# Reordering TensorE's output turns, logits and halves in the ramp of a routed feed-forward kernel

**Trace summary.** How to read it: one execution, slowest core, us unless ns; L and a number is a source line. 1 busy time by engine, 2 the same in 40 slices (tenths; PEclk the granted TensorE clock), 3 DMA queues, 4 the chain that set the end, 5 groups by cost and what they waited for, 6 DMA issues and landing times.

```text
span 231.6 us, 8045 instructions
## 1 busy us (share of the span) xinstructions
PE 219.3 (95%) x3514; PEld 122.5 (53%) x3514; DVE 147.5 (64%) x440; ACT 119.9 (52%) x132; POOL 34.3 (15%) x33
## 2 busy tenths in 40 slices
PE   3999999998999999999899999999999989999991
PEld 2897775453765545545544644554554725434330
DVE  2432889995699897589619892689639830770002
ACT  3537675345426523753357433734373427767662
POOL 2502203002402300140002400240012202000000
PEclk9999999999999999999999999999999999999997
DMA  6999999995970998699779999899974404485877
GB/s 166 378 413 323 345 406 404 413 360 204 366 245 3 358 367 319 237 364 376 299 267 328 368 383 334 294 353 369 349 294 184 178 8 183 185 339 207 345 287 277
DMA packets 19811, 68.76 MB, mean 297 GB/s; under 512 B 2430, under 2 KB 2944, under 8 KB 19776
## 3 DMA queue, kind: packets, MB, share of 16 engines
q1 hardware_dynamic: 19480, 68.17, 79.1%
q10 hardware_dynamic: 296, 0.07, 0.1%
HBM read 34.68 MB, written 33.55 MB: 295 GB/s over the span
## 4 chain that ended last, share of the span: by engine, by line
PE 84%; DVE 8%; ACT 2%; issue 2%; DMA 1%; ACTq 1%; DVEq 0%
PE out_ps L666 36%; PE p_ps L560 19%; PE p_ps L666 5%; PE p_ps L606 4%; DVE xT_sb L414 4%; PE p_ps L614 3%; PE p_ps L577 3%; PE p_ps L571 2%; PE p_ps L588 2%; PE out_ps L668 2%; DMA scores<-in_L_cond_b_dram 1%; PE out_ps L672 1%; ACT out_sb L304 1%; PE p_ps L594 1%; DVE out_sb L541 1%
## 5 line engine op out<-in xcount | busy, mean ns | idle before, releaser
L672 PE MATMUL out_ps<-x_sb,aT_own 64*64 64x512 f32 x228 | 106.2, 595 | 0.7 <-issue 0.7
L666 PE MATMUL out_ps<-x_sb,aT_own 64*64 64x512 f32 x228 | 105.9, 594 | 0.7 <-ACT out_sb L304 0.6
L304 ACT ACTIVATE out_sb<-out_ps,out_bias,w_sum 128x1024 f32<-128x1024 f32 (+1 forms) x57 | 65.8, 1194 | 47.4 <-PE out_ps L672 47.3
L668 PE MATMUL out_ps<-experts_sb,sT_sb 64*64 64x512 f32 x192 | 89.4, 598 | 0.0
L670 PE MATMUL out_ps<-experts_sb,sT_sb 64*64 64x512 f32 x192 | 89.4, 598 | 0.0
L414 DVE STREAM_TRANSPOSE xT_sb<-x_sb 128x1024 f32<-128x1024 f32 x56 | 64.8, 1214 | 23.5 <-DMA x_sb<-in_x_dram 23.5
L666 PEld LDWEIGHTS out_ps<-x_sb,aT_own 64*64 64x64 f32 x228 | 27.6, 133 | 54.8 <-issue 41.3
L560 PE MATMUL p_ps<-xT_sb,rT 32*64 32x256 f32 x1792 | 52.7, 377 | 1.8 <-issue 1.3
L560 PEld LDWEIGHTS p_ps<-xT_sb,rT 32*64 32x64 f32 x1792 | 40.2, 131 | 18.4 <-issue 12.6
L672 PEld LDWEIGHTS out_ps<-x_sb,aT_own 64*64 64x64 f32 x228 | 27.7, 132 | 2.1 <-issue 2.1
L251 POOL TENSOR_TENSOR z_halves<-z_halves 128x512 f32<-128x512 f32 x7 | 8.9, 1275 | 109.3 <-ACT z_halves L285 109.3
(11 more groups left out here) (111 smaller groups left out, 285.1 us busy)
## 6 DMA issues: line engine op xcount, KB each, us to landing
x_sb<-in_x_dram SPq DMA_DIRECT2D x64, 512.0 KB, 6.8
out_dram<-out_sb SPq DMA_DIRECT2D x62, 512.0 KB, 3.8
out_dram<-out_sb SPq DMA_DIRECT2D x4, 256.0 KB, 2.8
experts_sb<-n_L_ffn_expert_bias_dram SPq DMA_DIRECT2D x2, 256.0 KB, 13.6
out_sb<-L_ffn_router_weight_dram SPq DMA_DIRECT2D x1, 256.0 KB, 3.8
out_sb<-in_L_cond_weight_dram SPq DMA_DIRECT2D x4, 32.0 KB
out_sb<-in_cond_dram SPq DMA_DIRECT2D x1, 64.0 KB, 2.0
out_sb<-in_L_cond_W_dram SPq DMA_DIRECT2D x1, 64.0 KB
```

Of the source, the lines that this page charges most:

```text
L304: nc.scalar.activation(out_sb[:, j % OT, cols], out_bank(j)[:, cols], ACT.Identity, bias=out_bias[:, j % KEEP:j % KEEP + 1], scale=w_sum[: ...
L666: nc.tensor.matmul(into[low, to_a], aT_own[low, own, :], x_sb[low, s, to_a], start=first, stop=last)
L668: nc.tensor.matmul(into[low, to_b], sT[high, own_high, low], experts_sb[high, to_b], start=first, stop=last)
L672: done = nc.tensor.matmul(into[high, to_b], aT_own[high, own, :], x_sb[high, s, to_b], start=first, stop=last)
```

**Timings so far.**

- median of 3 runs: 231.15 us (230.95 to 233.53)
- profiled execution: time, span: 233.49 us, 231.6 us
- TensorE busy: 219.3 us (95%)
- VectorE busy: 147.5 us (64%)
- ScalarE busy: 119.9 us (52%)
- granted TensorE clock: 0.995
- chain that ended last: PE 84%, DVE 8%, ACT 2%, issue 2%
- ScalarE's eviction of an output tile (L304): 57 instructions, mean 1,194 ns

**Task.**

```python
# x: (128, 64, 1024), cond: (128, 128); all float32
h = gelu(cond @ W0 + b0); h = gelu(h @ W1 + b1)
att = softmax(h @ W2 + b2)                     # (128, 8)
agg_w = einsum('bk,koi->boi', att, weight)     # a 64x64 matrix for each b
agg_b = att @ bias_k
y = einsum('boi,bih->boh', agg_w, x) + agg_b[:, :, None]
flat = y.reshape(8192, 1024)
scores = softmax(flat @ router_weight.T + router_bias)   # 64 experts
topk_w, topk_idx = top_k(scores, 8)
w_dense = scatter(topk_w at topk_idx)          # (8192, 64)
out = x + (flat * topk_w.sum(-1) + w_dense @ expert_bias)
```

**Change tried.** Tile 6 of the first group (the seventh) is made in `p_high`, both its turns before `make_logits(2)`; tile 7 is made in the banks `even`, its first turn after the logits and its second between the two halves of the third group (index 2), whose first half now also waits until seven tiles are evicted. The waits for free banks are adapted. On VectorE the logits of group 3 are taken over (`begin(3)`) between the two halves of that group's transposition, not after them. ScalarE's order is not changed.

```diff
+        FIRST_HOME = [even, odd, even, odd, even, odd, p_high, even]
+
         def out_bank(j):
-            return TAIL_HOME[j - TAIL] if j >= TAIL else (even, odd)[j % 2]
+            return TAIL_HOME[j - TAIL] if j >= TAIL else FIRST_HOME[j] if j < GT else (even, odd)[j % 2]
...
             softmax(1)
             turn(2, 0)
             turn(2, 1)
-            for g in range(1, NG):
+            begin(2)
+            softmax(2)
+            turn(3, 0)
+            begin(3)
+            turn(3, 1)
+            softmax(3)
+            turn(4, 0)
+            turn(4, 1)
+            for g in range(3, NG):
                 begin(g + 1)
                 softmax(g + 1)
                 if g + 2 < NG:
...
+                    if g == 2:
+                        pe.wait_ge(out_kept, GT - 1)
                     if g >= 3:
                         pe.wait_ge(sT_kept, 2 * (g - 1))
...
-                    elif j >= 2:
+                    elif j in (GT - 1, GT):
+                        pe.wait_ge(out_kept, GT - 3 if j == GT - 1 else GT)
+                    elif j >= 2 and j != GT - 2:
                         pe.wait_ge(out_kept, j - 1)
...
             out_turn(0, 6, 0)
+            out_turn(0, 6, 1)
+            make_logits(2)
             out_turn(0, 7, 0)
-            make_logits(2)
-            out_turn(0, 6, 1)
+            make_half(2, 0)
             out_turn(0, 7, 1)
-            make_half(2, 0)
             make_half(2, 1)
-            pe.wait_ge(out_kept, GT)
+            pe.wait_ge(out_kept, GT - 2)
             make_sT(1)
             make_z(2)
             out_pair(1, 0)
```

**After the run.** The edit cost 1.3% of the run time.

The changed kernel takes 234.66 us (median of 22 runs, 232.34 to 237.19), against 231.59 us for the kernel before, measured as often. The ratio is 1.0126 (95% interval 1.0105 to 1.0148), which on 231.6 us is 2.9 us more. The forecast had 232.4 us in a range of 231.3 to 233.4: the side was right, the time lies outside. It started from 231.15 us, the median of three runs, which over 22 runs is 231.59 us.

A forecast was written before the change was run, and what follows sets the result against it. TensorE, busy 95% of the span, was taken to bound the kernel. Shares 2.0 us late, less the 0.49 us wait and about 0.3 us of gaps, left 1.2 us: 231.15 + 1.2 = 232.4 us, range 231.3 to 233.4.

The forecast's parts named there:

- The main cause: ScalarE evicts tile 7, delayed behind a 3.7 us half, before the third softmax's exponential, which ends 2.5 us late.
- the shares 2.0 us late: TensorE waits some 3 us and starts transposing the shares at 70.1 us instead of 68.09.
- all of TensorE's work behind the wait was counted at full clock: For TensorE's work after its wait for the shares, the forecast included no term for a slower clock.
- about 0.3 us of small gaps between share transposes and the outputs: Behind the wait for the shares, small TensorE gaps up to the outputs close, giving back about 0.3 us.
- The two waits to be removed: TensorE's waits before tile 6 (0.64 us, ScalarE's read-out) and the fourth group's half (0.49 us, logits take-over) both go.
- The rest stays to the end: Later stages show TensorE waiting for nothing, so the remaining 1.2 us delay lasts to the kernel's end.
- The price put on the other side, 229.8 us: If the late exponential is hidden under the second half and next tiles, only removed waits count: 1.3 us gained.

**Why the prediction was right in its side and wrong in its size.**

**The main cause was foreseen and is shown.** The changed order puts the second turn of the first group's last tile behind the first half of the third group, 3.7 us of TensorE work. ScalarE, whose order was not changed, evicts that tile before it does the third softmax's exponential. So the exponential ran at 63.86 us, though its input was ready at 59.24, and the shares came 3.1 us later than before, counted from a common event (as all times below that are set against the kernel before). With the exponential alone put ahead of that eviction, the kernel took 231.75 us instead of 234.66 (ratio to the kernel before 0.9998 instead of 1.0126). With nothing but that turn put between the two halves of the kernel before, the loss appeared in full (ratio 1.0153, interval 1.0070 to 1.0237).

**A term that was sized too small: the shares 2.0 us late.** The sum had the exponential ending at 64.9 us and the shares ready at 70.1; in the same count they came at 65.5 and 70.7. It left out small steps: the third group's first half started at 58.9 instead of 58.4, of which 0.23 us is a wait for the take-over of the logits, and the eviction began about 0.2 us after the product was done. The transposes of the shares started 2.8 us late. The sum also had the second half over at about 67 and then one wait of some 3 us; the half ended at 68.9, because 1.42 us of the standing fell in its middle, and the wait behind it was 1.96 us.

**The step that failed: all of TensorE's work behind the wait was counted at full clock.** The forecast put the clock at nothing and took off "about 0.3 us of small gaps between share transposes and the outputs". The gaps did close: with 14 extra transposes put into the wait, the stretch from the share transposes to the first output product took 1.90 us, against 2.27 in the kernel before. But in the changed kernel's profile TensorE had stood 1.42 and 1.96 us shortly before, its granted clock was 0.54 from 70 to 73 us, the 1.2 GHz level, and the stretch took 3.24 us; the first pass of that product took 0.73 us instead of 0.48. So the slow clock cost 1.6 us (3.24 - 1.90 and 0.73 - 0.48), and the stretch came out 1.2 us longer where 0.3 less had been forecast. With the 14 transposes the clock stayed at 1.00, the eight share transposes took 1.09 us instead of 1.60, and TensorE was 1.73 us earlier at the fourth group's half; the timed runs moved by 1.0 us (ratio 1.0081 instead of 1.0126, intervals just overlapping). That they move less than the profile fits with only about half of the changed kernel's executions losing the clock: ten of 22 had a mean granted clock over 0.993 and a median of 234.0 us, the other twelve 235.2. By the Trainium skill, "TensorE: Matmul & The Clock Gate", Part 1, TensorE's clock is gated to half rate when the engine has been idle and released again by activity. These traces agree: 0.54 after the two stands, 1.00 when the second of them is filled.

**The two waits to be removed were removed.** The 0.64 us in front of tile 6 and the 0.49 us in front of the fourth group's half are gone. The lag when that half starts was (81.51 + 0.99) - 79.05 = 3.45 us, where 1.2 us was forecast: 2.78 for the shares, plus 1.2 for the stretch behind them, less 0.49.

**"The rest stays to the end" held for most of it.** Of 3.45 us, 2.8 us were left at the end (233.4 + 0.99 against 231.6, 2.79 us), and 2.9 us by the ratio. Of the difference, 0.3 us is in two stands without a wait further on, 0.72 and 0.93 us before, 0.26 and 1.09 us after. That the two figures agree so well is in part luck, since both profiled executions were slower than the median of their kernel, 233.49 against 231.59 us and 235.27 against 234.66. Another 0.4 us of the miss is the start: the forecast was added to 231.15 us, and the kernel before has 231.59 over 22 runs.

**The price put on the other side, 229.8 us, was not simply there to be had.** It summed the removed waits. With the exponential early, the kernel took 231.75 us, no less than before, since TensorE stood 1.43 us in the middle of the second half, against 0.36 us in the kernel before. The forecast never looked at that stand; in the changed kernel it lies in front of the wait for the shares, and without it that wait would have been as much longer. With the tile's turn back ahead of both halves it grew to 2.00 us, the granted clock from 65 to 70 us fell to 0.66, and the kernel took 233.21 us; with the loads of four input tiles held back besides, the stand vanished and the kernel took 229.72 us (ratio to the kernel before 0.9938, 0.9910 to 0.9966).

**What to carry to other kernels.**

When a unit of work moves later on one engine, look in the programs of the other engines for what stands behind its consumer: an engine that runs in order hands the delay on to everything after it. Here one eviction, itself not urgent, held an exponential that the whole next group needed. Price a new wait on TensorE with the slow clock behind it, and see whether a short stand that no wait explains lies beneath: it comes to light when the wait is gone.

**What the runs showed of the hardware that was not expected.**

TensorE stood still with no wait of the program, in the ramp always at one place in the middle of the third group's second half, and what it waited for was its own next instructions. The page of the changed kernel has a queue for them:

```profile
q8 instruction: 28, 0.46, 0.8%
```

That is 28 packets of 16.4 KB in the whole execution, for the 7,134 instructions that the trace has for TensorE, weight loads and semaphores among them. By the Trainium skill, "Runtime: NRT & Kernel Launch", section "Instruction fetch mechanics", an engine's instructions come in blocks of 16 KiB, 256 instructions, over a DMA queue of its own, at a cost that is mostly hidden. Size and number of the packets agree (28 times 256 is 7,168).

The traces also have the time of every packet. The eight traces hold 14 stands without a wait, 0.26 to 2.24 us long. All of them stand between TensorE's 1,985th and 1,986th recorded instruction, or a whole multiple of 256 instructions further on, and all end 1.2 to 1.5 us after a packet of this queue has landed. At the place in question (us from the start of each span):

| kernel | packet landed | TensorE went on | stand |
|---|---|---|---|
| before | 64.78 | 66.18 | 0.36 |
| changed | 64.73 | 65.94 | 1.42 |
| changed, exponential ahead of the eviction | 65.12 | 66.57 | 1.43 |
| changed, 14 transposes in the wait | 64.92 | 66.33 | 1.42 |
| changed, tile 7's second turn back ahead of both halves | 64.82 | 66.13 | 2.00 |
| the same, loads of two input tiles held back | 64.82 | 66.33 | 2.24 |
| the same, loads of four input tiles held back | 62.95 | 64.37 | none |
| before, with tile 7's second turn between the halves | 63.12 | 64.82 | none |

So the earlier TensorE comes to the border of a block, measured against the packet, the longer it stands. The kernel before came there at 65.8 us and stood only 0.36; with tile 7's turn back ahead of both halves TensorE was there at 64.1. And the bulk transfers decide when the packet comes. Each of these eight packets took 0.9 to 1.5 us; what differed is when it began. With the DMA engines 0.76 to 1.05 busy from 61 to 64 us, it began at 63.7 to 64.1; with them 0.46 and 0.40 busy, at 61.5 and 62.2. Holding two tiles' loads emptied the engines from 64 us only, and the packet began at 63.78 us, against 63.76 with none held. On the cost the runs differ from the page, with up to 2.24 us in the open. When TensorE asked for a packet is not in the traces.

The fall of the clock can nearly double the price of a stand: behind the 2.00 us stand, 64 matrix instructions took 3.60 us instead of 1.98, so 2.00 us of standing cost 3.6 us. Behind the stand of 1.43 us, with no other near it, the granted clock stayed at 1.00.
